# Eight attention tiles ahead of the feed-forward stage, four late score banks, and a finish from PSUM

## What was changed

Tile 7 is handled ahead of the feed-forward stage (EARLY is 8, no longer 7). Eight late tiles remain, in a ring of four score banks where nine had five; the order of two banks and the waits that go with it change too. The third batch's first three tiles are no longer finished by whole-batch passes of VectorE (finish_most); all tiles of the last two batches are multiplied straight from PSUM, and x is added for four, three and one tiles at a time. TensorE gets eight small products on a free bank in two places: ahead of the scores of tile 5, and ahead of the first late transposes.

```diff
--- before.py
+++ after.py
@@ -192,12 +192,12 @@
         attn_bank = [bank[6], bank[5]]
         last_attn_bank = [bank[5], bank[0], bank[2], bank[1]]
         spare_attn_bank = bank[7]
-        up_bank = [bank[1], bank[0]]
+        up_bank = [bank[0], bank[1]]
         rowsT_bank = [bank[7], bank[2]]
         down_bank = bank[3:5]
 
         POOL_BATCHES = 2
-        EARLY = 2 * TB - 1
+        EARLY = 2 * TB
 
         def width(q):
 
@@ -222,9 +222,9 @@
 
             return rowsT_bank[t % 2][:, t // 2 % TB * P:(t // 2 % TB + 1) * P]
 
-        late_score_bank = [bank[2], bank[0], bank[1], attn_bank[0], spare_attn_bank,
-                           bank[2], bank[0], bank[1], bank[2]]
-        RING = 5
+        late_score_bank = [bank[2], bank[1], bank[0], spare_attn_bank,
+                           bank[2], bank[1], bank[0], bank[2]]
+        RING = 4
         assert EARLY + len(late_score_bank) == NT
 
         def score_at(n):
@@ -287,7 +287,7 @@
             parts = [(b * TB, (b + 1) * TB) for b in range(B - 1)] + [(NT - TB, NT - 1), (NT - 1, NT)]
             for b in [0, 2, 1, 3, 4]:
                 first, end = parts[b]
-                sp.wait_ge(result_ready[b], {B - 2: 2, B - 1: TB - 1}.get(b, 1))
+                sp.wait_ge(result_ready[b], 1)
                 sp.dma_start(out_tiles[:, first:end, :], gate_tok[:, first:end, :]).then_inc(stored, 16)
             sp.wait_ge(stored, 16 * (B + 1))
 
@@ -763,20 +763,6 @@
                                 row_inv[:, tiles].unsqueeze(2).broadcast_to([P, TB, D]), ALU.mult
                                 ).then_inc(attn_ready, 1)
 
-            def finish_most(b):
-
-                first, end = b * TB, (b + 1) * TB - 1
-                tiles = slice(first, end)
-                dve.wait_ge(prob_ready, end)
-                link(v.reciprocal(row_inv[:, tiles], row_sum[:, tiles]))
-                dve.wait_ge(attn_psum, end)
-                link(v.tensor_tensor(attn[:, tiles, :], attn_bank[b % 2][:, 0:(TB - 1) * D].rearrange("p (i d) -> p i d", d=D),
-                                     row_inv[:, tiles].unsqueeze(2).broadcast_to([P, TB - 1, D]), ALU.mult))
-                dve.wait_ge(gates_loaded[b], 16)
-                link(v.tensor_tensor(gate_tok[:, tiles, :], attn[:, tiles, :], gate_tok[:, tiles, :], ALU.mult))
-                v.tensor_tensor(gate_tok[:, tiles, :], gate_tok[:, tiles, :], x[:, tiles, :], ALU.add
-                                ).then_inc(result_ready[b], 1)
-
             def attend(n, first, end):
                 if n < end:
                     mask_zeros(n)
@@ -784,8 +770,6 @@
                     find_max(n)
                 if n == NT - TB:
                     finish_attention(1)
-                if n == NT:
-                    finish_most(B - 2)
 
             square_xT(ON_PE - 1)
             for i in range(ON_PE * TB, NT):
@@ -862,25 +846,43 @@
                 attend(n, EARLY, NT)
 
 
-            dve.wait_ge(prob_ready, NT)
-            link(v.reciprocal(row_inv[:, NT - TB - 1:NT], row_sum[:, NT - TB - 1:NT]))
-            dve.wait_ge(gates_loaded[B - 1], 16)
+            third, last = (B - 2) * TB, (B - 1) * TB
+
+            def invert_sums(first, end):
+
+                dve.wait_ge(prob_ready, end)
+                link(v.reciprocal(row_inv[:, first:end], row_sum[:, first:end]))
 
             def multiply(n):
 
-                where = spare_attn_bank if n < NT - TB else last_attn_bank[n % TB]
-                dve.wait_ge(attn_psum, n + 1)
-                v.scalar_tensor_tensor(out=gate_tok[:, n, :], in0=where[:, 0:D], scalar=row_inv[:, n:n + 1],
+                b, q = divmod(n, TB)
+                if b == B - 1:
+                    where = last_attn_bank[q][:, 0:D]
+                elif q == TB - 1:
+                    where = spare_attn_bank[:, 0:D]
+                else:
+                    where = attn_bank[b % 2][:, q * D:(q + 1) * D]
+                dve.wait_ge(gates_loaded[b], 16)
+                dve.wait_ge(attn_psum, max(n, third + TB - 2) + 1)
+                v.scalar_tensor_tensor(out=gate_tok[:, n, :], in0=where, scalar=row_inv[:, n:n + 1],
                                        in1=gate_tok[:, n, :], op0=ALU.mult, op1=ALU.mult).then_inc(prod_ready, 1)
 
-            first = NT - TB - 1
-            multiply(first)
-            for n in range(first, NT):
-                if n + 1 < NT:
-                    multiply(n + 1)
-                dve.wait_ge(prod_ready, n - first + 1)
-                done = result_ready[B if n == NT - 1 else n // TB]
-                v.tensor_tensor(gate_tok[:, n, :], gate_tok[:, n, :], x[:, n, :], ALU.add).then_inc(done, 1)
+            def add_input(first, end, done):
+
+                dve.wait_ge(prod_ready, end - (B - 2) * TB)
+                v.tensor_tensor(gate_tok[:, first:end, :], gate_tok[:, first:end, :], x[:, first:end, :], ALU.add
+                                ).then_inc(done, 1)
+
+            invert_sums(third, NT - 2)
+            for n in range(third, last + 1):
+                multiply(n)
+            add_input(third, last, result_ready[B - 2])
+            multiply(NT - 3)
+            invert_sums(NT - 2, NT)
+            multiply(NT - 2)
+            add_input(last, NT - 1, result_ready[B - 1])
+            multiply(NT - 1)
+            add_input(NT - 1, NT, result_ready[B])
 
         @block.tensor
         def _(pe):
@@ -986,9 +988,7 @@
                 b, q = divmod(n, TB)
                 w = width(q)
                 late = n - EARLY
-                if late == 3:
-                    pe.wait_ge(attn_ready, 1)
-                elif late == 8:
+                if late == 7:
                     pe.wait_ge(masked_ready, n - 2)
                 elif late >= RING:
                     pe.wait_ge(masked_ready, n - RING + 1)
@@ -1022,7 +1022,6 @@
                     pe.wait_ge(zT_ready[b + 2], 1)
                 if q == 0 and b >= 2:
                     pe.wait_ge(attn_ready, b - 1)
-                    pe.wait_ge(masked_ready, EARLY + 4)
                 if (b, q) == (B - 2, TB - 1):
                     pe.wait_ge(masked_ready, EARLY + RING)
                 if b == B - 1 and q > 0:
@@ -1039,6 +1038,9 @@
                 last.then_inc(attn_psum, 1)
 
             def attend(n):
+                if n == 5:
+                    pe.wait_ge(order_ready, 1)
+                    keep_busy(1, route_bank)
                 if n < EARLY:
                     scores(n)
                 if n == EARLY - 2:
@@ -1064,7 +1066,7 @@
                 if t == 0:
                     pe.wait_ge(order_ready, 1)
                 elif t == 1:
-                    pe.wait_ge(masked_ready, EARLY - 1)
+                    pe.wait_ge(masked_ready, EARLY - 2)
                 else:
                     pe.wait_ge(rowsT_ready, t - 1)
                 pe.wait_ge(gathered[t], 16)
@@ -1094,7 +1096,7 @@
                     if t >= 2:
                         pe.wait_ge(hidT_ready, t - 1)
                     else:
-                        pe.wait_ge(masked_ready, EARLY - 2 + 2 * t)
+                        pe.wait_ge(masked_ready, EARLY - 1 + t)
                     for c in range(H2 // P):
                         last = m.matmul(up_bank[t % 2][:, c * P:(c + 1) * P], up_cur[:, t % 3, c * P:(c + 1) * P],
                                         tile_at(rowsT, tiles[t]), start=True, stop=True)
@@ -1130,6 +1132,7 @@
             for n in range(EARLY + 1, EARLY + RING):
                 scores(n)
             pe.wait_ge(mixed_ready, PAIRS)
+            keep_busy(1, probT_bank[(EARLY + 1) % 2])
             for n in range(EARLY, NT + 1):
                 if n < NT:
                     transpose_prob(n)
```

## What the kernel has to compute

```python
xn = layernorm(x)                                  # eps 1e-5, no weights
q, k, v = xn @ WQ.T, xn @ WK.T, xn @ WV.T          # each 128 wide
scores = q @ k.T * 128 ** -0.5
masked = where(tril(scores) == 0, -inf, scores)    # exact zeros are masked too
s = softmax(masked) @ v

xr = rms_norm(xn, scale)
ids = argmin(dist2(xr, centroids))                 # one of 8 experts per token
a, g = split(xr @ up_w[e])                         # 256 each
y = (a * silu(g)) @ down_w[e]                      # taken where ids == e
out = x + s * silu(y + xn)
```

## Where the time went without the edit

| | before |
|---|---|
| median of 3 runs | 90.2 us (89.65 to 90.68) |
| profiled execution, its own time | 89.97 us |
| its span | 88.2 us |
| PE busy | 77.6 us (88%) |
| DVE busy | 65.5 us (74%) |
| ACT busy | 48.6 us (55%) |
| POOL busy | 52.8 us (60%) |
| chain that ended last | PE 61%, DVE 15%, issue 9%, ACT 7%, POOL 3% |
| granted TensorE clock, 20 to 82 us / after 82 us | 1.00 / 0.81 |

### Its profile

The page is one execution under the profiler, slowest core; times in us unless marked ns, Lnnn a source line. Parts: engine busy times, 40 slices in busy tenths (PEclk is TensorE's granted clock), DMA queues, the critical chain, the costliest instruction groups (busy, mean ns, idle before and its releaser), DMA issues.

```text
span 88.2 us, 2092 instructions
## 1 busy us (share of the span) xinstructions
PE 77.6 (88%) x604; PEld 68.0 (77%) x604; DVE 65.5 (74%) x230; ACT 48.6 (55%) x139; POOL 52.8 (60%) x86
## 2 busy tenths in 40 slices
PE   0797999969997999999999999999998979999900
PEld 0786999725575798889999999999995739598800
DVE  0299956799999980886777767787763799999960
ACT  0636897478534979615344556435433588858300
POOL 6956577991008778778773087876866760199300
PEclk9999999999999999999999999999999999999995
DMA  0892699999992323324234000111110101974065
GB/s 29 243 256 69 168 359 250 353 317 347 275 289 86 99 91 119 99 87 119 80 99 123 7 30 30 60 60 37 60 59 30 60 33 34 271 203 124 0 182 175
DMA packets 12059, 11.93 MB, mean 135 GB/s; under 512 B 1033, under 2 KB 9745, under 8 KB 12049
## 3 DMA queue, kind: packets, MB, share of 16 engines
q1 hardware_dynamic: 10464, 8.59, 32.1%
q0 software_dynamic: 1280, 3.15, 11.5%
q10 hardware_dynamic: 304, 0.07, 0.5%
HBM read 7.61 MB, written 4.19 MB: 134 GB/s over the span
## 4 chain that ended last, share of the span: by engine, by line
PE 61%; DVE 15%; issue 9%; ACT 7%; POOL 3%; DVEq 0%; POOLq 0%
PE banks L1099 22%; PE banks L1121 12%; PE banks L1001 8%; PE banks L893 5%; PE banks L1037 4%; DVE pen L743 3%; PE banks L1013 2%; PE banks L925 2%; PE banks L1071 2%; DVE gate_tok L873 2%; POOL xs L359 1%; ACT L407 1%; DVE gate_tok L776 1%; ACT xnT L450 1%; PE banks L935 1%
## 5 line engine op out<-in xcount | busy, mean ns | idle before, releaser
L1099 PE MATMUL banks<-rowsT,up_cur 128*128 x184 | 24.5, 276 | 0.3 <-DVE hidT L844 0.2
L1099 PEld LDWEIGHTS banks<-rowsT,up_cur 128*128 128x128 f32 x184 | 22.4, 192 | 0.7 <-issue 0.7
L384 POOL DMA_INDIRECT rows<-rows_dram,token_of x16 | 16.2, 1011 | 10.8 <-DVE token_of L706 6.2
L389 POOL DMA_INDIRECT gate_dram<-gate,token_of x16 | 16.0, 1002 | 9.1 <-ACT gate L541 8.8
L534 ACT ACTIVATE silu_g<-banks 128x256 f32<-128x256 f32 x23 | 8.8, 384 | 16.7 <-PE banks L1099 16.7
L844 DVE TENSOR_TENSOR hidT<-banks,silu_g 128x256 f32<-128x256 f32 x23 | 9.8, 425 | 9.6 <-ACT silu_g L534 8.2
L1121 PE MATMUL banks<-down,hidT 128*128 x92 | 14.0, 277 | 0.3 <-DVE rows L851 0.3
L1121 PEld LDWEIGHTS banks<-down,hidT 128*128 128x128 f32 x92 | 12.0, 192 | 0.9 <-issue 0.9
L1001 PE MATMUL banks<-xnT,zT 128*128 128x128 f32 (+3 forms) x32 | 11.4, 452 | 1.2 <-ACT zT L411 0.7
L1037 PE MATMUL banks<-values,probT 128*128 128x128 f32 x80 | 12.2, 283 | 0.1
L1037 PEld LDWEIGHTS banks<-values,probT 128*128 128x128 f32 x80 | 10.2, 191 | 1.5 <-ACT probT L418 1.2
(11 more groups left out here) (124 smaller groups left out, 124.8 us busy)
## 6 DMA issues: line engine op xcount, KB each, us to landing
up<-in_L_ffn_up_w_dram SPq DMA_DIRECT2D x1, 2048.0 KB, 9.3
rows_dram<-rows_out SPq DMA_DIRECT2D x4, 512.0 KB, 4.3
x<-in_L_attn_x_dram SPq DMA_DIRECT2D x4, 256.0 KB, 4.1
gate_tok<-gate_dram SPq DMA_DIRECT2D x4, 256.0 KB, 4.5
out_dram<-gate_tok SPq DMA_DIRECT2D x3, 256.0 KB, 2.3
rows<-rows_dram,token_of POOLq DMA_INDIRECT x16, 2.8
gate_dram<-gate,token_of POOLq DMA_INDIRECT x16, 2.2
out_dram<-gate_tok SPq DMA_DIRECT2D x1, 192.0 KB, 2.6
```

The lines of the kernel that those rows point to most:

```text
L384: g.indirect_dma_start(rows[:, t, :], None, rows_dram, bass.IndirectOffsetOnAxis(token_of[:, t:t + 1], 0)).then_inc(gathered[t], 16)
L389: g.indirect_dma_start(gate_dram, bass.IndirectOffsetOnAxis(token_of[:, t:t + 1], 0), gate[:, t, :], None).then_inc(scattered, 16)
L1099: last = m.matmul(up_bank[t % 2][:, c * P:(c + 1) * P], up_cur[:, t % 3, c * P:(c + 1) * P], tile_at(rowsT, tiles[t]), start=True, stop=True)
```

## Expected

The prediction took TensorE to bound the feed-forward stage (40 to 66 us) and VectorE the late score tiles after it. Its terms, +1.9 - 0.6 - 1.35 - 0.4 = -0.45 us, gave 89.7 us, range 88.8 to 90.7.

## On the chip

New time over old: 0.9862, so faster.

The changed kernel takes 89.19 us as the median, beside 90.49 us for the kernel before in the same series. The ratio is 0.9862, with a 95% interval from 0.9827 to 0.9897, so it is faster by about 1.25 us. Every ratio and interval here compares only those executions of each kernel that lie within 1.5% of its own fastest, which leaves few in some series.

What follows compares the result with a forecast made beforehand.

Steps and rivals of the forecast that it cites:

- Early stage: Feed-forward stage on TensorE: tile 7 brings about 2.4 us forward, holes absorb about 0.5, so it starts about 1.9 us later.
- End of the pairs' stage: Among the last pairs on TensorE: the narrow score product, 0.22 instead of 0.86 us, gives 0.6 us back.
- Late tiles: After the feed-forward stage: VectorE has one 512-wide tile less, saving 1.35 us; the four-bank ring still delivers scores in time.
- The finish: At the end: a 384-wide PSUM pass and stretched additions go, a 512-wide addition under the same load replaces them; gain 0.4 us.
- Idle products: Small added TensorE products fall into gaps and cost nothing; the granted clock is 1.00 up to 82 us already.
- The way to a slower kernel: The finish gains nothing under GpSimd's load and the early stage takes the full 2.4 us: 90.7 us; no separate chance given.

## Review

### Why the prediction was right, and where its sizes were off

The prediction was 89.7 us, 0.45 us less than before, with a range of 88.8 to 90.7 us; it gave within 1% the largest chance (0.46) and faster by over 1% a chance of 0.34. Measured were 89.19 us and 1.4% less, so not the outcome with the largest chance. The direction and the range held, and the gain was nearly three times the forecast.

The main cause of the gain is the new finish: the last two batches' products read the attention result from PSUM, so VectorE no longer has its two passes of 384 columns with both inputs in SBUF, which GpSimd's work held up to 1.20 and 1.51 us; of the additions left, the one of 512 columns took 0.68 us and the one of 384 columns 0.79 us. With the new finish alone on the kernel before the ratio was 0.989 (0.985 to 0.993), 1.0 of the 1.25 us. With the old finish put back into the changed kernel it was 0.998 (0.992 to 1.003, from 5 of 12 executions). What the old finish suffered from was shown by itself: with GpSimd's four instructions cut to 8 of 128 columns in the kernel before, VectorE's two passes of 384 columns fell from 1.20 and 1.51 us to 0.56 us each, and the ratio was 0.987 (0.981 to 0.993). How much of the gain lies in VectorE's shorter way and how much in the stores that go out sooner is not settled.

Before, both passes ended 0.42 us after a GpSimd instruction did: 81.13 after 80.71 us, 82.67 after 82.25 us. In the changed kernel an addition of 512 columns that began 0.15 us ahead of GpSimd's instruction took 0.68 us, and GpSimd's was stretched to 1.66 us. In the execution that was profiled of the changed kernel without its idle products GpSimd began 0.23 us ahead, and the same addition took 1.58 us. The Trainium skill, "SBUF — State Buffer", section "SBUF: two separate sides", states this as a lock on a port pair that the two engines share: a VectorE operation with two SBUF inputs, or a GpSimd operation, holds it for the whole instruction once it has started. The traces agree with that, in both orders of starting, and in that the products with a PSUM input kept to about 0.34 us each beside GpSimd.

Point by point, by the terms of the forecast's sum:

- **Early stage, forecast +1.9 us, measured +1.49.** The mechanism was right: TensorE is the bound of the pairs' stage and tile 7's work delays it. The added work was 2.25 us, close to the 2.4 forecast. Its holes were undersized: they took 0.73 us instead of 0.5. For a while the chain of before ran over ScalarE's table load, and what TensorE did for the moved tile in that time cost nothing: TensorE stood idle for 0.36 us between the transposes at 29.6 us and the fourth up product before, and not at all after.
- **End of the pairs' stage, forecast -0.6 us, measured -0.68.** Right: the narrow score product took the wide one's place.
- **Late tiles, forecast -1.35 us, measured -1.30.** Right. The ring of four banks held up nothing of weight.
- **The finish, forecast -0.4 us, measured -0.9.** This is the step that was mis-sized. The forecast named the 384-wide PSUM pass that goes and the addition of 1.51 us, not the multiplication of 1.20 us that goes too, and it let the new 512-wide addition run under the same load as the old passes. In the changed kernel that addition took 0.68 us, because it began 0.15 us ahead of GpSimd's instruction. The load that the forecast had in mind is real: the execution with GpSimd ahead had 1.58 us. The forecast did not ask which of the two would start first. From the last row maximum to VectorE's end the time fell from 6.07 to 5.47 us, 0.60 us. The forecast also left out what follows VectorE: the third batch's store went at 83.64 us with the second's behind it, and the four stores crowded behind 83.6 us. With 82.01 us for the third batch's store the time from VectorE's end to the end of the span fell from 3.0 to 2.7 us. With only the stores put in the order of the batches in the kernel before it fell to 2.57 us in the trace; its timed ratio of 0.988 (0.980 to 0.995) comes from 3 of 7 executions, and the median of all seven is no better than that of the kernel before, so the order alone is not shown to gain.
- **Idle products, forecast nothing, no effect seen.** Without them the changed kernel's ratio was 0.985 (0.980 to 0.991). Alone on the kernel before they went with 1.2% more time (1.006 to 1.018) in four executions; in the profiled one the lateness of 2.25 us arose ahead of them. Why all four were slower stays open.

The sum of the measured terms is 1.49 - 0.68 - 1.30 - 0.60 - 0.3 = -1.4 us, the difference of the two spans. The terms of moving the tile alone come to -0.49 us, where the forecast had -0.05. The timed runs do not resolve them: the ratio went from 0.989 to 0.986 by the moved tile where the finish was new, and from 1 to 0.998 where it was old, about 0.2 us each time, and both lie within the intervals. In the one trace of the moved tile under the old finish VectorE ended only 0.13 us sooner, after a start that is counted off. A 128-column addition took 0.61 instead of 0.28 us there, beside an instruction of GpSimd, whose work had begun 1.3 us later than before, 0.51 us of it the later start. Whether the two parts of the change are worth more together than one by one stays open. The way to a slower kernel named in the forecast, that the finish would gain nothing, did not come about.

### What to carry to other kernels

Where VectorE and GpSimd both finish results, look at the length of VectorE's passes with two SBUF inputs beside that of a pass of the same width with a PSUM input: if they differ (here 1.20 and 1.51 us against 0.56), feed the product from PSUM, or keep GpSimd away from that stretch. Where such a pass has to stay, see which of the two engines starts first: the same addition took 0.68 us when it began ahead of GpSimd's instruction and 1.58 us when it began behind it. Follow the end past the last compute instruction: a batch that is ready sooner moves its bytes in time in which the DMA engines have nothing to do, and one store in order behind a late one holds its bytes back. Work moved ahead of a bound stage costs what it takes there less the holes, so find the holes in the chain of waits, and count as a hole every stretch in which the chain leaves the bound engine.

### What the runs showed of the hardware

Without the idle products TensorE stands idle for about half a microsecond around 26.5 us (0.46 us in the kernel before), where it waits for VectorE's row maximum, and in some executions its granted clock fell from there on. In the profiled execution of the changed kernel without idle products, one of 91.08 us, the windows are (length, busy time of each engine, then the granted clock as the first of the last three numbers):

```profile
26.00:28.00 2.00, 1.54 (x8) 1.01 (x8) 1.88 (x9) 0.98 (x3) 1.38 (x2) 0.82 0.59 172
28.00:30.00 2.00, 2.00 (x10) 1.69 (x9) 1.88 (x8) 1.36 (x4) 1.70 (x2) 0.50 0.50 144
30.00:32.00 2.00, 2.00 (x14) 1.51 (x13) 1.04 (x4) 0.85 (x4) 1.39 (x3) 0.83 0.28 80
32.00:34.00 2.00, 2.00 (x15) 1.43 (x15) 1.43 (x5) 1.32 (x5) 1.48 (x2) 1.00 0.39 119
```

A clock of 0.50 is the lower level, 1.2 GHz. With the new finish alone the same stretch had 0.50 from 28 to 30 us too, and there a group of three transposes took 0.87 us, where it took 0.52 us at the full clock. With the stores reordered it had 0.53. The kernel before and the one with GpSimd's light finish, also without the idle products, kept 1.00 there, and so did all three profiled executions with them (the full change, the old finish put back, the idle products alone). Three of five without and none of three with them fits a protection in some executions. It does not show one, as each is a single execution, and the medians show no gain. The mean clock of whole executions does not tell the two apart either: 0.982 to 0.999 over the twenty of the changed kernel, 0.977 to 0.998 over the seven without idle products.
